# Attention and a gated feed-forward on eight cores: exponentials of joined blocks, a norm begun inside the last head, ten early w1 blocks

## The edit

The scores of the last eight blocks of a head are joined into three units (two blocks, two blocks, four blocks), each with one exponential and with masks over pairs; a head has 11 units instead of 16. The absolute sums on ScalarE move to units 1, 4, 6 and 10, and eight of them, not twelve, stand ahead of attention. The chunks X are taken in the order 2, 3, 0, 1 and loaded in quarters, WV in halves, and the first chunk's values are computed in two halves; the residual rows XR are loaded as soon as the tiles whose memory they take are free, four of them after the second chunk. In the last head, row block 3 has a PSUM bank to itself, and blocks 0 to 3 have their statistics taken before the head ends. The first norm writes only the bf16 copy; the spill stores the rows before the norm, behind the last absolute sum, and the norm of the reloaded rows is done again by ScalarE. Ten w1 blocks, not six, come before the w1/w3 stream, with 21 absolute sums in between. The second norm holds one tile for each 128 rows, and normalises whole rows on ScalarE (the last tile half on each engine).

```diff
-NF = 6
+NF = 10
...
+UNITS = [[(b, 0)] for b in range(8)] + [[(8, 0), (9, 512)], [(10, 0), (11, 512)],
+                                        [(12, 0), (13, 256), (14, 512), (15, 640)]]
+NU = len(UNITS)
...
+    QNE = [at("QNE%d" % i, R2 + i * 4096, 2048, BF16) for i in range(4)]
+    QNL = [at("QNL%d" % i, R3 + 24576 + i * 4096, 2048, BF16) for i in range(4)]
...
+    X2 = [at("X2_%d" % t, R0 + t * 8192 if t < 4 else R3 + (t - 4) * 8192, 2048, F32)
+          for t in range(8)]
...
+    pair_mask = [CB[:, 128 + 256 * e:384 + 256 * e].rearrange("p (k n) -> p k n", n=128)
+                 for e in range(2)]
...
+    CHUNKS = (2, 3, 0, 1)
+    t_wk, t_wv, t_x = [None] * GG, [None] * 2, [[None] * 4 for _ in range(4)]
+    def load_x(c):
+        for qu in range(4):
+            t_x[c][qu] = dma("pool", X[c][:, qu * 2048:(qu + 1) * 2048],
+                             d_xT[c][:, qu * 2048:(qu + 1) * 2048], "x%d%d" % (c, qu))
...
+    load_x(CHUNKS[0])
     for g in range(1, GG):
         t_wk[g] = dma("pool", WK[g][:], d_wk[g], "wk%d" % g)
+    for hf in range(2):
+        t_wv[hf] = dma("pool", WV[:, hf * 4096:(hf + 1) * 4096],
+                       d_wv[:, hf * 4096:(hf + 1) * 4096], "wv%d" % hf)
+    for c in CHUNKS[1:]:
+        load_x(c)
...
+    PRE = 8
+    LATE = [2, 2, 3, 3, 3, 4, 4]
+    spq = [("a", j) for j in range(PRE + 48)]
+    ja = PRE + 48
+    for k in range(NF):
+        spq.append(("w", k))
+        n = 3 if k < 3 else LATE[k - 3]
+        spq += [("a", j) for j in range(ja, ja + n)]
+        ja += n
+    assert ja == NAB
+    NE = len(spq)
+    spq += [("w", k) for k in range(NF, NWT)]
+    sp_slot = [n % 5 if n < NE else (n - NE) % 3 for n in range(len(spq))]
...
+                    slot_free[s] + (t_x[3] if kind == "a" and i == 0 else []))
...
+        def v_mm(tt, ecs):
+            b = bs[tt]
+            for ec in ecs:
+                t_pv[tt] = put("pe", lambda e, b=b, c=c, tt=tt, ec=ec: e.matmul(
                     bank(b), X[c][:, ec * 512 + tt * 128:ec * 512 + (tt + 1) * 128],
                     WV[:, ec * 512:(ec + 1) * 512],
+                    start=(ec == 0), stop=(ec == NEC - 1)),
+                    (bfree[b] if ec == 0 else []) + [t_wv[ec // 8]], sig=(ec == NEC - 1))
+        def v_out(tt):
             kb = c * 4 + tt
+            t = put("dve", lambda e, b=bs[tt], kb=kb: e.tensor_tensor(
                 vt4[:, kb * 4:kb * 4 + 4, 0:128],
                 bank(b).rearrange("p (g d) -> p g d", g=4),
+                BV[:].rearrange("p (g d) -> p g d", g=4), ALU.add), [t_pv[tt], t_bv])
+            bfree[bs[tt]] = [t]
+            return t
+        if c == CHUNKS[0]:
+            for tt in range(4):
+                v_mm(tt, range(8))
+            for tt in range(4):
+                v_mm(tt, range(8, NEC))
+        else:
+            for tt in range(4):
+                v_mm(tt, range(NEC))
+        for tt in range(4):
+            kv_done = [v_out(tt)]
+        t_vend[c] = t_pv[3]
+    for _ in range(PRE):
+        drain(abs_go("act", 1))
+    t_xr = [dma("pool", XR[s][:], d_xq[s], "xr%d" % s,
+                [t_vend[3] if s < 4 else t_kend[1] if s < 6 else t_vend[1]]) for s in range(8)]
...
+    def o_bank(h, s):
+        if h == HH - 1:
+            return (4, 4, 4, 7, 5, 5, 6, 6)[s]
+        return (4, 4, 4, 5, 5, 5, 6, 6)[s]
...
+    def scores(gi):
+        h, u = divmod(gi, NU)
+        s0 = (gi % 2) * 1024
+        p.wait("pe", [t_ex[gi - 2]] if gi >= 2 else bfree[0] + bfree[1] + bfree[2] + bfree[3])
         p.wait("pe", q_ready[h] + kv_done)
+        for b, off in UNITS[u]:
+            i, kb, n = blk_of(b)
+            for o in range(0, n, 512):
+                m = min(512, n - o)
+                last = (b, off) == UNITS[u][-1] and o + 512 >= n
+                t = put("pe", lambda e, kb=kb, i=i, o=o, m=m, off=off: e.matmul(
+                    psum[:, s0 + off + o:s0 + off + o + m], KT[h // 4][:, kb * 128:(kb + 1) * 128],
+                    QT[h % 3][:, i * 128 + o:i * 128 + o + m], start=True, stop=True), sig=last)
+        t_sc[gi] = t
+    def exps(gi):
+        h, u = divmod(gi, NU)
+        s0 = (gi % 2) * 1024
+        n = {8: 1024, 9: 384, 10: 768}.get(u, 1024 - 128 * (u // 2))
+        if u == 9:
+            dst = PT[gi % 4][:].rearrange("p (k n) -> p k n", n=512)[:, :, 0:n]
+            src = psum[:, s0:s0 + 1024].rearrange("p (k n) -> p k n", n=512)[:, :, 0:n]
         else:
+            dst, src = PT[gi % 4][:, 0:n], psum[:, s0:s0 + n]
+        t_ex[gi] = put("act", lambda e: e.activation(dst, src, AF.Exp),
+                       [t_sc[gi], t_av[gi - 4] if gi >= 4 else None])
+    def mask(gi):
+        h, u = divmod(gi, NU)
+        pt = PT[gi % 4]
+        if u >= 8:
+            for i, off, step in {8: [(4, 0, 512)], 9: [(5, 0, 512)],
+                                 10: [(6, 0, 256), (7, 512, 128)]}[u]:
+                v = pt[:, off:off + 2 * step].rearrange("p (k n) -> p k n", n=step)[:, :, 0:128]
+                t_mk[gi] = put("dve", lambda e, v=v, i=i: e.tensor_tensor(
+                    v, v, pair_mask[i % 2], ALU.mult), [t_ex[gi], t_cb])
+        elif u % 2 == 0:
+            t_mk[gi] = put("dve", lambda e: e.tensor_tensor(pt[:, 0:128], pt[:, 0:128], tri, ALU.mult),
+                           [t_ex[gi], t_cb])
+        else:
+            t_mk[gi] = put("dve", lambda e: e.tensor_scalar(
+                pt[:, 0:128], pt[:, 0:128], CFT[:, C_OTH + u // 2:C_OTH + u // 2 + 1], None,
+                ALU.mult), [t_ex[gi]])
+    def av(gi):
+        h, u = divmod(gi, NU)
+        p.wait("pe", [t_ex[gi]])
+        todo = [(b, off, s) for b, off in UNITS[u] for s in range(b // 2 + 1, 8)]
+        diag = [(b, off, b // 2) for b, off in UNITS[u]]
         opened = set()
+        for n, (b, off, s) in enumerate(todo + diag):
+            i, kb, _ = blk_of(b)
+            ob = o_bank(h, s)
+            first = b == 0 and ob not in opened
+            opened.add(ob)
+            waits = [t_mk[gi]] if s == i else []
...
+            t = put("pe", lambda e, s=s, off=off, i=i, kb=kb, b=b, first=first: e.matmul(
...
+    QFILL = ({0: 1, 1: 6, 2: 1, 3: 6, 4: 2}, {6: 6, 7: 2, 8: 6, 9: 2})
...
+        if k < 4:
+            qn_free[k] = [t_sc[NU * 4 * (k + 1) - 1]]
+        if k == NF:
+            qn_free[4:8] = [slot_free[3], slot_free[3], slot_free[4], slot_free[4]]
...
+    AACT = (1, 4, 6, 10)
+    ADVE = (3, 4, 6, 9)
...
+    def ln_stats(ss):
+        for s in ss:
+            bnst(s, 3)
+        for s in ss:
+            t_var[s] = put("dve", lambda e, s=s: e.bn_aggr(
+                col(SM, S_MV + 2 * s, 2),
+                BNS[:, s * 24:(s + 1) * 24].rearrange("p (c k) -> p c k", k=6)), [t_bn[(s, 3)]])
+    def ln_scale(mv0, rstd0, nmr0, s, n, after):
+        mv = SM[:, mv0 + 2 * s:mv0 + 2 * (s + n)].rearrange("p (s k) -> p s k", k=2)
+        sd, rs, nm = [SM[:, c0 + s:c0 + s + n].rearrange("p (s k) -> p s k", k=1)
+                      for c0 in (S_STD, rstd0, nmr0)]
+        t = put("act", lambda e: e.activation(sd, mv[:, :, 1:2], AF.Sqrt, bias=col(CFT, C_EPS)),
+                after + [t_cf])
+        t = put("dve", lambda e: e.reciprocal(rs, sd), [t])
+        return put("dve", lambda e: e.scalar_tensor_tensor(
+            nm, mv[:, :, 0:1], -1.0, rs, ALU.mult, ALU.mult), [t])
+    t_var = [None] * 8
...
+    def ln_bf(eng, s):
+        after = [t_nm[s], t_av[NST - 1], t_tr[s - 4][1] if s >= 4 else None]
+        if eng == "act":
+            t_xb[s] = put("act", lambda e: e.activation(
+                XB[s % 4][:], XR[s][:], AF.Identity, bias=col(SM, S_NMR + s),
+                scale=col(SM, S_RSTD + s)), after)
+        else:
+            t_xb[s] = put("dve", lambda e: e.tensor_scalar(
+                XB[s % 4][:], XR[s][:], col(SM, S_MV + 2 * s), col(SM, S_RSTD + s),
+                ALU.subtract, ALU.mult), after)
+    TRB = [(0, 1), (4, 7), (2, 3), (0, 1), (0, 1), (2, 3), (0, 1), (2, 3)]
...
+            if hf == 0:
+                t = put("dve", lambda e, pb=pb, dst=dst: e.tensor_copy(dst, pb), [t_tr[s][hf]])
+            else:
+                t = put("act", lambda e, pb=pb, dst=dst: e.activation(dst, pb, AF.Copy), [t_tr[s][hf]])
...
+    for gi in range(NST + LAG):
+        h, u = divmod(gi, NU)
+        last = h == HH - 1
+        if gi < NST:
+            scores(gi)
+        if gi >= LAG:
+            av(gi - LAG)
+        if gi < NST and not last:
+            if h == 11 and u == 0:
+                scale_fin(0, scale_mm(0, scale_sum(0), 7), 7)
+            for hf in range(2):
+                e0 = sum(v for k_, v in QFILL[hf].items() if k_ < u)
+                for ec in range(e0, e0 + QFILL[hf].get(u, 0)):
+                    q_mm(h + 1, hf, ec, 7)
+        if gi < NST:
+            exps(gi)
+            if u in AACT and not last:
+                step(act_bg, "act")
+        if NU <= gi < NST and u < 2:
+            o_evac(h - 1, 5 + u)
+        if gi < NST:
+            mask(gi)
+            if u == 7:
```

(265 more changed lines are left out.)

205 lines of the change are left out of this document (47 added, 158 removed).

## What the kernel has to compute

```python
# x: (4, 2048, 2048); 16 heads of 128, 4 key/value groups; HIDDEN = 5461
q = einsum('bse,hed->bhsd', x, Wq) + bq          # same for k, v with 4 groups
scores = einsum('bhqd,bhkd->bhqk', q, k) / sqrt(128)   # causal
out = softmax(scores) @ v
x = layernorm(x + out)
def ternary_quant(w):
    s = mean(abs(w))
    return clip(round(w / s), -1, 1) * s
h1 = x @ ternary_quant(w1).T
h3 = x @ ternary_quant(w3).T
x = layernorm(x + (silu(h1) * h3) @ ternary_quant(w2).T)
```

## Where the time went without the edit

| | |
|---|---|
| median of 3 runs | 1505.34 us (1504.28 to 1506.43) |
| profiled execution | 1505.77 us, span 1504.2 us on the slowest core |
| spans of the eight cores | 1493.0 to 1504.2 us |
| mean granted TensorE clock, slowest core | 0.953 |
| PE busy | 1307.0 us (87%) |
| DVE busy | 876.1 us (58%) |
| ACT busy | 453.8 us (30%) |
| moved by DMA | 326.74 MB, mean 217 GB/s |

### Its profile

How to read it: one execution, slowest core, us unless ns; L and a number is a source line. 1 busy time by engine, 2 the same in 40 slices (tenths; PEclk the granted TensorE clock), 3 DMA queues, 4 the chain that set the end, 5 groups by cost and what they waited for, 6 DMA issues and landing times.

```text
span 1504.2 us, 19421 instructions; the slowest of 8 cores (1493.0 to 1504.2 us)
## 1 busy us (share of the span) xinstructions
PE 1307.0 (87%) x6822; PEld 622.9 (41%) x6822; DVE 876.1 (58%) x1340; ACT 453.8 (30%) x700; POOL 73.0 (5%) x139
## 2 busy tenths in 40 slices
PE   4899588888886267499999999999999999999995
PEld 1344244444443233144444444444444444444442
DVE  0122356767674552476676667667678358685856
ACT  0033557766665344402332332323001000000003
POOL 2001000000000010000000000000000000000000
PEclk9999889999998579699999999999999999999998
DMA  9998977687743259947776776776544564444437
GB/s 155 168 271 297 323 222 237 215 249 229 247 170 145 108 197 319 351 157 263 252 272 254 277 264 249 282 269 234 199 169 160 177 237 145 156 140 161 138 107 224
DMA packets 52191, 326.74 MB, mean 217 GB/s; under 512 B 5504, under 2 KB 5760, under 8 KB 16640
## 3 DMA queue, kind: packets, MB, share of 16 engines
q1 hardware_dynamic: 31888, 193.36, 36.9%
q0 software_dynamic: 20208, 132.13, 28.7%
HBM read 329.66 MB, written 16.78 MB: 230 GB/s over the span
## 4 chain that ended last, share of the span: by engine, by line
PE 71%; DMA 9%; ACT 8%; issue 6%; DVE 5%; POOL 0%; DVEq 0%; ACTq 0%; SPq 0%; POOLq 0%
PE ps L629 38%; PE ps L797 18%; PE ps L312 4%; ACT PT L393 4%; PE ps L337 4%; DMA ST<-w_sb 4%; ACT ST L238 3%; PE ps L299 3%; DMA XR<-xq 3%; DMA WV<-wv_sb 3%; PE ps L384 2%; PE ps L417 2%; ACT XB L591 1%; DVE QT L347 1%; PE ps L602 1%
## 5 line engine op out<-in xcount | busy, mean ns | idle before, releaser
L629 PE MATMUL ps<-XT,QN 128*128 128x512 bf16 x2752 | 601.9, 382 | 15.3 <-DVE QN L481 14.4
L629 PEld LDWEIGHTS ps<-XT,QN 128*128 128x128 bf16 x2752 | 270.7, 99 | 344.7 <-issue 25.4
L797 PE MATMUL ps<-W2Q,G 128*128 128x512 bf16 x1376 | 300.1, 380 | 7.5 <-DVE X L804 4.7
L481 DVE SCALAR_TENSOR_TENSOR QN<-ST,SM,QN 128x1024 bf16<-128x1024 f32 x172 | 221.0, 1285 | 18.3 <-DVE QN L479 0.5
L797 PEld LDWEIGHTS ps<-W2Q,G 128*128 128x128 bf16 x1376 | 134.7, 98 | 172.7 <-issue 12.9
L393 ACT ACTIVATE PT<-ps 128x1024 bf16<-128x1024 f32 (+7 forms) x256 | 162.8, 651 | 141.5 <-PE ps L384 123.6
L642 ACT ACTIVATE SIL<-ps,SM 128x512 f32<-128x512 f32 x74 | 50.9, 687 | 422.5 <-PE ps L629 412.8
L337 PE MATMUL ps<-X,WQ 128*128 128x512 bf16 x512 | 145.8, 392 | 30.2 <-DVE QT L347 30.1
L479 DVE TENSOR_SCALAR QN<-ST,SM 128x1024 bf16<-128x1024 f32 x172 | 128.4, 747 | 32.7 <-DMA ST<-w_sb 32.6
L651 DVE SCALAR_TENSOR_TENSOR G<-ps,SM,SIL 128x512 bf16<-128x512 f32 x74 | 55.2, 750 | 143.4 <-PE ps L629 143.4
L238 ACT ACTIVATE ST<-ST 128x1024 f32<-128x1024 f32 x116 | 122.1, 1053 | 45.2 <-DMA ST<-w_sb 45.1
(11 more groups left out here) (54 smaller groups left out, 556.7 us busy)
## 6 DMA issues: line engine op xcount, KB each, us to landing
ST<-w_sb SPq DMA_DIRECT2D x172, 1024.0 KB, 5.6
W2F<-w_sb POOLq DMA_DIRECT2D x80, 1024.0 KB, 7.1
X<-xT POOLq DMA_DIRECT2D x8, 1024.0 KB, 54.5
WQ<-wq_sb POOLq DMA_DIRECT2D x16, 512.0 KB, 8.3
XR<-xq POOLq DMA_DIRECT2D x8, 1024.0 KB, 21.1
x1spill<-XR POOLq DMA_DIRECT2D x8, 1024.0 KB, 4.3
out<-X SPq DMA_DIRECT2D x32, 256.0 KB, 3.3
W2F<-w_sb POOLq DMA_DIRECT2D x8, 768.0 KB, 5.4
```

The costliest lines, as they stand in the source:

```text
L481: return put("dve", lambda e: e.scalar_tensor_tensor(dst, src, col(SM, S_NT + which), dst, ALU.is_lt, ALU.subtract), [t])
L629: t = put("pe", lambda e, ec=ec: e.matmul(bank(b), QN[k % 4][:, ec * 128:(ec + 1) * 128], XT[:, ec * 1024 + hf * 512:ec * 1024 + (hf + 1) ...
L797: return put("pe", lambda e: e.matmul(bank(t), G[hc][:, t * 128:(t + 1) * 128], W2Q[j % 3][:, hl * 512:(hl + 1) * 512], start=(hc == 0), s ...
```

## A guess before measuring

Stages were priced alone: transfers before attention, no full engine but round trips in the heads, loads before the stream. Savings of 18, 22, 32 and 4 us sum to 76, so 1430 us, range 1402 to 1462.

## Timing with the edit

New time over old: 0.970, so faster.

The changed kernel takes 1459.8 us (median of 4 runs, 1459.0 to 1461.5) against 1505.3 us: the ratio is 0.970, 95% interval 0.968 to 0.972, so 46 us less. That is inside the forecast range at its slow edge; the gain is 46 us where 76 us were summed. Executions in which one half of the cores ran slow at a lower granted clock (one of the kernel before, some in the experiments) are left out of every time given here.

A forecast was written before the change was run, and what follows sets the result against it.

The forecast's parts named there:

- the five terms that it did sum: Whole kernel: 18 us before attention, 22 heads, 32 together for norm-to-stream and w1 units leaving the stream, 4 last norm; 76 us.
- Before attention, 18 us: Before attention: four residual rows under the projections, four fewer weight blocks, start on half of WV; transfers stay saturated; 18 us.
- The heads, 1.5 us shorter each, 22 us.: Attention: eleven units in place of sixteen, absolute sums spread out, save 1.5 us a head, 22 us over 15 heads.
- should bring PE to about 91%: Steady attention: eleven units with absolute sums spread out raise PE busy from 84% to about 91%.
- The slow outcome that the prediction named: Shorter heads and 28 late blocks hit saturated transfers: heads +2 us (+32), late stage +25, about 1512 us; slower 0.04.
- Norm to stream, 119 us instead of 123.: First norm to w1/w3 stream: about 28 blocks loaded, not 22, yet the stage takes 119 us instead of 123.
- Starts on them earlier: First norm to stream: the new order starts earlier on its about 28 blocks; one reason for 119 us.
- Does not write the spill: First norm to stream: the new order does not write the spill there; one reason for 119 us.
- Eight units leave the stream, 28 us.: w1/w3 stream: eight more w1 units leave it, at 3.47 us each, 28 us.
- The last norm, 4 us.: Last norm: gives up 8.0 us of DVE passes, but 8.4 MB of output must still leave; 4 us.

## Looking back

### Why the prediction got the direction and overstated the gain

The main cause of the 46 us is the first norm: begun in the last head, one pass from f32 rows to the bf16 copy, shared by VectorE and ScalarE. With the norm alone put back to its old form the kernel took 1497.1 us instead of 1459.8 (33 us more by the ratios to the kernel before on the same chip). It counts twice: the first w1 unit comes 24 us earlier, and the weight loads of the stage behind it, whose slots are set free by work queued behind the norm, restart 35 us earlier (505.0 against 540.3 us), so that the w1/w3 stream starts 40 us earlier (607.7 against 647.8 us); 3 us of these differences lie ahead of attention and are not the norm's. The prediction gave the norm no term of its own. Two of the five terms that it did sum failed, the heads and the stage from the norm to the stream; that the total still came out inside its range, 2 us from the edge, owes something to luck.

By stages of the slowest core's trace:

| stage | before, us | after, us | difference |
|---|---|---|---|
| to the first query matmul | 143.7 | 136.7 | -7.0 |
| from there to the first norm's square root | 359.8 | 338.0 | -21.8 |
| square root to the w1/w3 stream | 121.9 | 133.0 | +11.1 |
| stream to the first w2 matmul | 554.5 | 526.5 | -28.0 |
| w2 and the last norm | 324.3 | 323.4 | -0.9 |

Point by point:

- *Before attention, 18 us, from rows loaded under the projections, four blocks fewer and an earlier start.* Right in size: 7.0 us up to the first query matmul, and loading the residual rows late again cost 11.7 us (1471.5 us). Together 18.7 us.
- *The heads, 1.5 us shorter each, 22 us.* Here the prediction failed: the step that eleven units "should bring PE to about 91%". PE fell to 79% and a head went from 19.8 to 20.7 us (from 20.1 to 20.4 over nine heads). The joined units did take away the round trips through the exponential; the change also moved the second query evacuation into the last unit, behind its masks and an absolute sum on VectorE, and the next head's scores waited 2.2 us for it. With the sixteen units put back the kernel took 1451.4 us, 8 us less; with the eleven units kept and that evacuation and its matmuls earlier, 1431.2 us, with heads of 18.4 us over nine. Between these two the joining is worth 20 us, close to the 22 of the forecast; what was not read from the diff was the order of VectorE's list at the turn of a head. But the way to it is not the one that was forecast: even then PE was busy 82% of the stretch, not 91%. Over nine heads TensorE's idle time was 3.2 us a head, as good as the 3.3 of the kernel before, since waits for evacuations stand where the round trips were, and it was busy 15.2 us a head instead of 16.8. Why the same matmuls kept it busy for less time is not shown. The slow outcome that the prediction named, heads 2 us longer in saturated transfers, did not come: the transfers were at 0.74 from 200 to 370 us, and a head grew by 0.3 us.
- *Norm to stream, 119 us instead of 123.* It took 133 us. Two reasons were given for a shorter stage in spite of more loads, and both failed. "Starts on them earlier": the transfers moved nothing from 475 to 505 us, since all five slots were full and their readers stood behind the norm (the next quantisation on VectorE) or behind the norm and three w1 units (the absolute sums on ScalarE). "Does not write the spill": the 8.4 MB spill was moved to 586.8 us, still inside the stage, beside the loads of the first w3 blocks; with the spill issued near 475 us instead, TensorE's wait for the first of these blocks fell from 18.6 to 10.1 us and the stage from 133.0 to 125.8. The Trainium skill ("Trainium Kernel Development and Optimization", Key Constraints) says that transfers issued from the SP, ACT and POOL queues run on the same 16 engines and interleave; the trace agrees, as spill and loads are on two queues and the load took 14.8 us beside the spill, 6.4 us without it.
- *Eight units leave the stream, 28 us.* Exact: 28.0 us. But they did not come free: with six early blocks instead of ten the stage before the stream was 22 us shorter, and the whole kernel took 1464.4 to 1464.9 us. Ten early blocks are worth 4 to 5 us net, hardly clear of the noise.
- *The last norm, 4 us.* 0.9 us in the profiled executions. VectorE no longer sets the pace, but each whole-row pass on ScalarE holds up the next square root: one tile every 2.9 us.

Short of the sum by 30 us: 11 in the two stages up to the norm, 15 in the stage behind it, 3 at the end. In the first two stages some 6 us were won by statistics taken inside the last head, which the sum did not count; without them the shortfall there would be larger.

### What to carry to other kernels

When units of a pipeline are joined, write down the list of every helper engine around the seam between two rounds: one evacuation queued behind work that nobody waits for cost more here than the joining could give. When a stage is limited by loads, look at what their slots wait for: work that shortens the path to the first release counts again in the stage behind it, and stores belong where the transfers stand still.

### What the runs showed of the hardware

In the heads of the changed kernel the granted clock was 0.93 (200 to 370 us; 0.92 to 0.94 over the eight cores), against 0.98 before the change (0.98 to 1.00); with the evacuation earlier it was 0.98 again (0.98 to 1.00). Between the two levels of 2.4 and 1.2 GHz this means that TensorE spent more of the stretch at the lower one, with matmuls up to 634 ns beside the usual 379. TensorE's longest wait there was 2.4 us in the changed kernel and 1.8 us with the earlier evacuation; so part of the cost of the wait was a slower engine. Over nine heads a head got 2.0 us shorter with the earlier evacuation: idle time fell by 0.7 us (3.9 to 3.2) and busy time by 1.3 us (16.5 to 15.2). About half or more of the 28.6 us, as an estimate from these, would then be the slower engine and not the wait itself; some matmuls are missing from the records, and it was not measured by itself.

```profile
core 5: us, PE busy (x) PEld busy (x) DVE busy (x) ACT busy (x) POOL busy (x), PEclk, DMA share, GB/s
200.00:370.00 170.00, 143.14 (x1084) 79.83 (x1083) 112.13 (x298) 115.24 (x201) 4.76 (x9) 0.98 0.73 230
```

```profile
200.00:370.00 170.00, 136.00 (x1059) 83.06 (x1057) 105.48 (x260) 111.55 (x158) 4.75 (x9) 0.93 0.74 229
```

```profile
200.00:370.00 170.00, 139.71 (x1134) 86.28 (x1154) 113.63 (x281) 119.46 (x172) 4.75 (x9) 0.98 0.85 250
```

The three windows are of the kernel before, the changed kernel, and the one with the earlier evacuation (stretch, its length and PE busy, then as the first line says); PEclk is the granted clock.
